# One block for the first attention's setup and first batch, with row maxima by 32-row matmuls

### What is the reference?

```python
def _L0_xattn_ref(query, key, value, Wq, bq, Wk, bk, Wv, bv, Wo, bo):
    ...
    Q = split_heads(query @ Wq + bq)
    K = split_heads(key @ Wk + bk)
    V = split_heads(value @ Wv + bv)
    scores = jnp.einsum('bhqd,bhkd->bhqk', Q, K) / jnp.sqrt(jnp.float32(D))
    attn = jax.nn.softmax(scores, axis=-1)
    ...
    return out @ Wo + bo
...
# second layer: the same, with masks over keys before the softmax
    attn = jnp.where(mask, attn, jnp.asarray(-100000000.0, attn.dtype))
    attn = jnp.where(pad_mask[:, None, None, :], attn, jnp.asarray(-100000000.0, attn.dtype))
...
x = x + _L0_xattn_ref(_layernorm(x, axis=-1), ctx_1024, ctx_1024, ...)
x = x + _L0_ffn_ref(_layernorm(x, axis=-1), ...)     # expert choice
x = x + _L1_xattn_ref(_layernorm(x, axis=-1), ctx_1024, ctx_1024, mask, pad_mask, ...)
x = x + _L1_ffn_ref(_layernorm(x, axis=-1), ...)     # zone mixture
```

### Which lines change?

The setup of the first layer becomes part of the block of its attention: x of batches 0 and 1 is loaded between the context and the weights, the norms of both come first on VectorE, and the values of the 16 batches are made between the steps of the first batch. The copies of the keys shrink to two heads' width (each 32-row group holds its own pair of heads), so the maxima are made by 32-row matmuls of 128 columns into four banks, half of the heads at a time; VectorE's reductions read the four banks at once. In the second layer the mask is added first, by four 512-column matmuls for each half of the heads, from a mask by rows (`mask_tok`) that VectorE writes for each batch. The new rows are turned after tile 2 instead of 1, the attention is turned ahead of the maxima, and POOL waits for the first normalised rows.

```diff
+        pool.tensor_tensor(half_sums[:, :], headmask[:, 0:HH // 2], headmask[:, HH // 2:HH], ALU.add).then_inc(made, 1)
+        pool.wait_ge(made, 8 + PAIR_ROWS)
+        pool.tensor_tensor(evenodd[:, :], half_sums[:, 0:2], half_sums[:, 2:4], ALU.add).then_inc(made, 1)
...
+    def load(sp, first_rows=None, more_rows=None):
+        sp.dma_start(ctx_in[:, :, :], w["ctx"].rearrange("(n p) d -> p n d", p=P)).then_inc(ctx_loaded, 16)
+        if first_rows:
+            first_rows()
+        sp.dma_start(wk[:, :, :], w["wk"].rearrange("(c p) d -> p c d", p=P)).then_inc(wk_loaded, 16)
+        if more_rows:
+            more_rows()
+        sp.dma_start(wv[:, :, :], w["wv"].rearrange("(c p) d -> p c d", p=P)).then_inc(wv_loaded, 16)
...
+            dve.tensor_scalar(kv["mask_rows"][:, :, :], rows32[:, :, :].bitcast(U8), BIG, -BIG, ALU.mult, ALU.add)
+            dve.tensor_scalar(kv["pad_rows"][:, :, :], pads32[:, :, :].bitcast(U8), BIG, -BIG, ALU.mult, ALU.add)
...
+def attention(nc, const, kv, psum, src, dst, dst_normed, dst_turned, logits_all, setup_of=None):
...
-        kb_hi, kb_lo = sc.sb("kb_hi", [P, 2, KC, HH, SK], F32R), sc.sb("kb_lo", [P, 2, KC, HH, SK], F32R)
+        kb_hi, kb_lo = sc.sb("kb_hi", [P, 2, KC, 2, SK], F32R), sc.sb("kb_lo", [P, 2, KC, 2, SK], F32R)
...
-            for b in range(3):
-                load(b, b % 2, b // 2)
+            if setup:
+                setup["load"](sp, lambda: load(0, 0, 0), lambda: load(1, 1, 0))
+            else:
+                for b in range(2):
+                    load(b, b, 0)
+            load(2, 0, 1)
...
+            def own_values(b, p):
+                pool.tensor_copy(v_cur[:, p, 0:NP * 2 * VW], kv["v"][:, bass.ds(b, 1), :, :].rearrange("p o j c -> p (o j c)")).then_inc(v_ready, 1)
 
             def input_side(b, p, half):
+                at_start = isinstance(b, int) and b == 0
                 after(pool, av_made, done(TT, b - 1, 0))
+                if at_start:
+                    pool.wait_ge(norm_in, TT)
+                    if setup:
+                        pool.wait_ge(setup["made"], setup["made_all"])
+                        pool.wait_ge(setup["k_out"], 2 * KC)
                 pool.sem_inc(passed, 1)
-                pool.tensor_copy(v_cur[:, p, 0:NP * 2 * VW], kv["v"][:, bass.ds(b, 1), :, :].rearrange("p o j c -> p (o j c)")).then_inc(v_ready, 1)
+                if not (at_start and setup):
+                    own_values(b, p)
 
                 after(pool, st_made, done(NP, b - 1, 0))
-                hm = const["headmask"][:, :].unsqueeze(2).to_broadcast([P, HH, SK])
-                for c in range(KC):
-                    for out, k in ((kb_hi, kv["kT_hi"]), (kb_lo, kv["kT_lo"])):
-                        cols = k[:, c, bass.ds(b * SK, SK)].bitcast(F32).unsqueeze(1).to_broadcast([P, HH, SK])
-                        pool.tensor_tensor(out[:, p, c, :, :], cols, hm, ALU.mult).then_inc(kb_ready, 1)
+                own = const["evenodd"][:, :].unsqueeze(1).unsqueeze(3).to_broadcast([P, KC, 2, SK])
+                for out, k in ((kb_hi, kv["kT_hi"]), (kb_lo, kv["kT_lo"])):
+                    cols = k[:, :, bass.ds(b * SK, SK)].bitcast(F32).unsqueeze(2).to_broadcast([P, KC, 2, SK])
+                    pool.tensor_tensor(out[:, p, :, :, :], cols, own, ALU.mult).then_inc(kb_ready, 1)
...
+            if setup:
+                pool.wait_ge(setup["v_out"], 2 * B)
+                own_values(0, 0)
...
-            def maxima(b, p, tiles):
-                if 0 in tiles:
+            def maxima(b, p, c):
+                if c == 0:
                     pe.wait_ge(q_hi, done(KC, b, KC))
-                    pe.wait_ge(kb_ready, done(2 * KC, b, 2 * KC))
+                    pe.wait_ge(kb_ready, done(2, b, 2))
                     after(pe, max_ready, b)
-                    after(pe, exp_done, done(NP, b - 1, PAIR_ROWS + 2))
+                    after(pe, exp_done, done(NP, b - 1, NP))
                     if masked:
-                        pe.wait_ge(mask_ready, b + 1)
-                for t in tiles:
-                    for c in range(KC):
-                        after(pe, s_taken, done(TT * KC, b, t * KC + c - 1))
-                        m = pe.matmul(psum[:, 2 + c, :], qT_hi[:, p, c, t * P:(t + 1) * P], kb_hi[:, p, c, :, :],
-                                      start=True, stop=not masked)
-                        if masked:
-                            m = pe.matmul(psum[:, 2 + c, :], mask_cur[:, p, t * P:(t + 1) * P], const["keysel"][:, :, :],
-                                          start=False, stop=True)
-                        m.then_inc(s_made, 1)
+                        pe.wait_ge(mask_ready, done(2, b, 2))
+                else:
+                    pe.wait_ge(s_taken, done(TT * KC, b, c * TT))
+                if masked:
+                    for j in range(PAIR_ROWS):
+                        pe.matmul(psum[:, 2 + j, :], const["ident16"][:, :],
+                                  mask_tok[:, p, :, :].unsqueeze(2).to_broadcast([P, TT, 2, SK]), start=True, stop=False)
+                for t in range(TT):
+                    for j in range(PAIR_ROWS):
+                        rows = slice(j * ROWS, (j + 1) * ROWS)
+                        m = pe.matmul(psum[:, 2 + j, t * P:(t + 1) * P], qT_hi[rows, p, c, t * P:(t + 1) * P],
+                                      kb_hi[rows, p, c, :, :], start=not masked, stop=not masked or t == TT - 1)
+                m.then_inc(s_made, 1)
...
                 if masked:
-                    for out, rows, heads in quarters:
-                        pe.matmul(out, const["keysel"][:, 0:2, :], mask_cur[:, p, :], start=False, stop=True).then_inc(st_made, 1)
+                    for j, (out, rows) in enumerate(quarters):
+                        keys = slice(j % 2 * SK, (j % 2 + 1) * SK)
+                        pe.matmul(out, const["keysel"][keys, :, :], mask_cur[keys, p, :], start=False, stop=True).then_inc(st_made, 1)
...
                 for t in range(TT):
                     weighted_values(b, p, t)
-                    if nxt:
-                        maxima(b + 1, 1 - p, [t])
-                    if t == 1 and there(b - 1):
+                    if t == 2 and there(b - 1):
                         if nxt:
                             pe.wait_ge(q_lo, done(KC, b + 1, KC))
                         else:
                             pe.wait_ge(a_lo, done(KC, b, 0))
                         turn_new(b - 1, 1 - p)
+                    if nxt and t % 2 == 0:
+                        maxima(b + 1, 1 - p, t // 2)
+                turn_attention(b)
                 if nxt:
                     turn_maxima(b + 1)
-                turn_attention(b)
                 if there(b - 1):
...
-            turn_input(0, 0)
-            queries(0, 0)
-            maxima(0, 0, range(TT))
-            turn_maxima(0)
+            def set_up_and_first():
+                pe.wait_ge(setup["ident_made"], 2)
+                setup["turn_context"](pe)
+                for i in range(2 * KC):
+                    setup["keys"](pe, i)
+                pe.wait_ge(setup["turned_twice"], KC)
+                turn_input(0, 0)
+                for b in range(0, 4):
+                    setup["values"](pe, b)
+                pe.wait_ge(setup["split_lo"], 1)
+                queries(0, 0)
+                for b in range(4, 8):
+                    setup["values"](pe, b)
+                maxima(0, 0, 0)
+                for b in range(8, 12):
+                    setup["values"](pe, b)
+                maxima(0, 0, 1)
+                for b in range(12, B):
+                    setup["values"](pe, b)
+                pe.wait_ge(cleared, 2)
+                turn_maxima(0)
+                pe.wait_ge(setup["made"], setup["made_all"])
+                pe.wait_ge(setup["split_lo"], 2)
+                pe.wait_ge(setup["small_loaded"], 5 * 16)
+
+            if setup:
+                set_up_and_first()
+            else:
+                pe.wait_ge(cleared, 2)
+                turn_input(0, 0)
+                queries(0, 0)
+                for c in range(KC):
+                    maxima(0, 0, c)
+                turn_maxima(0)
...
+            if setup:
+                setup["context_out"](act)
+                setup["high_parts"](act)
             input_hi(0, 0)
             queries_hi(0, 0)
...
+                pads = kv["pad_rows"][:, bass.ds(b, 1), :].to_broadcast([P, TT, SK])
+                dve.tensor_tensor(mask_tok[:, p, :, :], kv["mask_rows"][:, :, :], pads, ALU.min).then_inc(mask_ready, 1)
...
-            def maxima(b, tiles):
+            def maxima(b, c, tiles):
                 if 0 in tiles:
-                    after(dve, max_turned, b)
+                    if c == 0:
+                        after(dve, max_turned, b)
+                    dve.wait_ge(s_made, done(KC, b, c + 1))
                 for t in tiles:
-                    for c in range(KC):
```

(101 more changed lines are left out.)

19 lines of the change are left out of this document (9 added, 10 removed).

### What did one profiled run look like?

How to read it: one execution, slowest core, us unless ns; L and a number is a source line. 1 busy time by engine, 2 the same in 40 slices (tenths; PEclk the granted TensorE clock), 3 DMA queues, 4 the chain that set the end, 5 groups by cost and what they waited for, 6 DMA issues and landing times. The chain is left out here.

```text
span 2507.1 us, 39144 instructions
## 1 busy us (share of the span) xinstructions
PE 2249.2 (90%) x14482; PEld 1944.1 (78%) x14535; DVE 1466.9 (59%) x3129; ACT 861.7 (34%) x1210; POOL 466.0 (19%) x413
## 2 busy tenths in 40 slices
PE   5888888565899976999999599999999999999999
PEld 3777777543788874778777488888888888888888
DVE  5777777476454526776776586454545454444544
ACT  1444544202454422444444342222222222222222
POOL 3222222100666542222221230000000000000000
PEclk8999999775899997999999799999999999999999
DMA  2121211200444430211110310000000000000000
GB/s 72 35 67 50 75 50 59 73 5 13 117 99 93 70 36 32 68 59 50 67 59 35 130 39 26 26 26 26 26 26 26 26 26 26 26 26 26 24 11 9
DMA packets 109304, 114.83 MB, mean 46 GB/s; under 512 B 15440, under 2 KB 97936, under 8 KB 109200
## 3 DMA queue, kind: packets, MB, share of 16 engines
q1 hardware_dynamic: 96912, 96.29, 12.0%
q0 software_dynamic: 12288, 17.05, 4.1%
HBM read 62.72 MB, written 50.59 MB: 45 GB/s over the span
## 5 line engine op out<-in xcount | busy, mean ns | idle before, releaser
L1802 DVE TENSOR_TENSOR zmix_hid<-zmix_act_gate,psum 128x1024 f32<-128x1024 f32 x128 | 156.4, 1222 | 372.1 <-issue 347.0
L143 PE MATMUL psum<-zmix_wd_hi,zmix_hid_hi 128*128 128x256 f32 x1024 | 289.6, 283 | 2.2 <-DVE zmix_acc L1793 1.9
L145 PE MATMUL psum<-zmix_wd_hi,zmix_hid_lo 128*128 128x256 f32 x1024 | 289.8, 283 | 0.0
L144 PE MATMUL psum<-zmix_wd_lo,zmix_hid_hi 128*128 128x256 f32 x1024 | 289.7, 283 | 0.0
L1753 ACT ACTIVATE zmix_hid_hi<-zmix_hid 128x1024 fp32r<-128x1024 f32 x128 | 135.5, 1059 | 394.1 <-PE psum L145 282.4
L1745 ACT ACTIVATE zmix_act_gate<-psum 128x1024 f32<-128x1024 f32 x128 | 131.6, 1028 | 379.1 <-PE psum L145 379.1
L597 PEld LDWEIGHTS psum<-att_v_cur,att_probs 128*128 128x128 f32 x2048 | 247.3, 193 | 9.6 <-ACT att_probs L697 3.6
L597 PE MATMUL psum<-att_v_cur,att_probs 128*128 128x96 f32 x2048 | 247.1, 274 | 2.7 <-ACT att_probs L697 2.7
L1807 DVE TENSOR_TENSOR zmix_hid_lo<-zmix_hid,zmix_hid_hi 128x1024 fp32r<-128x1024 f32 x128 | 158.8, 1241 | 135.2 <-ACT zmix_hid_hi L1753 134.3
L1793 DVE SCALAR_TENSOR_TENSOR zmix_acc<-psum,zmix_weight,zmix_acc 128x256 f32<-128x256 f32 x512 | 211.7, 477 | 1.6 <-PE psum L145 1.6
L143 PE MATMUL psum<-zmix_xT_hi,zmix_wg_hi 128*128 128x512 f32 x512 | 201.9, 394 | 10.8 <-DVE zmix_xT_lo L1782 10.8
(11 more groups left out here) (282 smaller groups left out, 4704.0 us busy)
## 6 DMA issues: line engine op xcount, KB each, us to landing
x<-att_x_new SPq DMA_DIRECT2D x32, 512.0 KB, 2.9
att_x_in<-in_x SPq DMA_DIRECT2D x16, 512.0 KB, 3.8
rows<-att_normed_new SPq DMA_DIRECT2D x16, 512.0 KB, 3.0
att_x_in<-x SPq DMA_DIRECT2D x16, 512.0 KB, 3.9
turned<-att_newT SPq DMA_DIRECT2D x16, 512.0 KB, 2.8
zmix_xn<-turned SPq DMA_DIRECT2D x16, 512.0 KB, 4.5
zmix_acc<-x SPq DMA_DIRECT2D x16, 512.0 KB, 4.1
out_x<-zmix_acc SPq DMA_DIRECT2D x16, 512.0 KB, 3.2
```

Source lines behind the costliest of these rows:

```text
L143: pe.matmul(out, st_hi, mv_hi, start=first, stop=False)
L144: pe.matmul(out, st_hi, mv_lo, start=False, stop=False)
L145: return pe.matmul(out, st_lo, mv_hi, start=False, stop=last)
L1802: dve.tensor_tensor(hid[:, :, :], act_gate[:, :, :], psum[:, 2:4, :], ALU.mult).then_inc(up_out, 1)
```

### What were the times without the change?

| | us |
|---|---|
| median of 3 runs | 2517.88 (2516.51 to 2521.32) |
| the profiled execution: its time, its span | 2509.05, 2507.1 |
| PE busy over the span | 2249.2 (90%) |
| DVE, ACT, POOL busy over the span | 1466.9, 861.7, 466.0 |
| 0 to 68 us: PE, DVE, ACT, POOL busy | 36.09, 37.46, 9.85, 23.57 |
| 250 to 350 us (first attention): PE, DVE, POOL busy | 89.52, 73.82, 27.16 |
| 1150 to 1250 us (second attention): PE, DVE, POOL busy | 93.90, 71.14, 27.23 |

### Did it help?

The edit saved 2.4% of the run time.

The changed kernel took 2459.65 us in the median (before: 2517.2 us); the ratio is 0.976, 95% interval 0.9742 to 0.9778. One of its four executions fell in a slow state, at a mean granted clock of 0.822 instead of 0.955 (2616.58 us), and is left out of the ratio; the other three took 2453.73 to 2461.97 us, 2457.34 in the median. The profiled execution took 2457.34 us with a span of 2455.3 us. The profiled execution of the kernel before took 2509.05 us, 8 us under its median, so the traces lie closer together (51.8 us) than the medians (57.6 us).

A forecast was written before the change was run, and what follows sets the result against it. The prediction took a start where engines wait for one another and TensorE-paced attention batches as the bounds. 2518 less 21 (start), 25 (first layer) and 12 (second layer) gave 2460 us, range 2436 to 2488.

The forecast's parts named there:

- The start was to give 21 us: Start of the first attention: loading x during setup and early norms bring first scores from 69.03 to 46 to 48 us.
- The bank wait goes: First layer's batches: TensorE's 0.98 us wait at the second pair of maxima vanishes, as eight reductions have four banks.
- The 32 small matmuls: First layer's maxima: 32 matmuls of 128 columns run side by side, 0.9 to 1.8 us a batch against 2.2.
- Turning the attention first: First layer's batches: this 1.04 us of work hides part of the 1.52 us wait before the maxima are turned.
- 1.7 us a batch in the first layer: First attention's batches: total saving from maxima, bank wait and turning order, 25 us in 15 batches.
- 0.8 in the second: Second attention's batches: 0.8 us saved each, 12 us in all, with no bank wait and eight mask matmuls remaining.
- POOL's lighter work lies off the path: POOL's copies of the keys: it writes a quarter as much, with no gain in time counted.
- The other side: Batches of both attentions: small matmuls run serially, 3.5 to 4.2 us, and waits merely move; 2557 us, slower given 0.04.

### Why was the prediction right in its total and where its steps failed?

The forecast was 2460 us, in 2436 to 2488; the kernel took 2459.65 us against 2517.2 us. That the total is met this closely is partly luck: some terms were off, there were gains that had no term, and a loss of 6.5 us in the traces had none either.

The main cause of the gain is that TensorE stands still less, at the start and in the batches of both attentions, and not that its work became shorter: its busy time fell only from 2249.2 to 2240.3 us, the span by 51.8 us. Of these, 19.2 us are the start, 23.9 and 12.4 us the batches of the two attentions.

- *The start was to give 21 us, with VectorE as the longest engine left.* Right: the first scores moved from 69.03 to 49.88 us, 19.2 us. With the setup put back into a block of its own they came at 66.95 us and the kernel took 2470.81 us. Single traces tell this term to within some 5 us: with the same start, the first scores came between 46.15 and 50.67 us.
- *The bank wait goes, as the reductions have four banks.* Right as far as it goes, and a step was missing: the new rows. In the kernel before they were ready at 258.23 us and turned at 258.28 us, so the bank wait hid a wait for ScalarE. What frees the batch is four banks together with the order of the turns: the new rows turned a tile later, and the attention turned ahead of the maxima. With both of these put back to the old order and all the rest of the change the kernel took 2532.74 us, slower than before; with the new rows alone turned early again, 2486.48 us. With the wide maxima of before on two banks, in the new order, the first layer's batch took 24.47 us, on four 23.02 us; the change has 23.55 and the kernel before had 25.47 us.
- *The 32 small matmuls were to take 0.9 to 1.8 us where the wide ones take 2.2.* They take 1.2 us, in the range (the working given, a quarter of 0.41 us eight times or twice that, comes to 0.8 to 1.6), but this is the step that failed as a saving: a wide pair costs 0.39 us beyond the 16 products it follows (2.24 less 1.85 us from start to start), 1.56 us a batch, so only 0.36 us is saved. And with wide maxima on four banks the first layer's batch was 0.53 us shorter than in the change, and the kernel took 2448.76 us. The small ones do run side by side, 16 in 0.67 us. The Trainium skill, "TensorE: Matmul & The Clock Gate", section "The mechanism", states that weights for a row group that doesn't conflict are loaded ahead of matmuls in flight, so that tiles overlap; this trace agrees (16 small ones in 0.67 us, against 8 full transposes in 1.04).
- *Turning the attention first hides part of the 1.52 us before the maxima.* Right, but given no size: what is left is a wait of 0.81 us before the attention, so 0.7 us were hidden. The order was worth more than that, since with the maxima ahead TensorE waited 2.00 us in every batch of the changed form, and putting that back on top of the early new rows cost another 46 us (2486.48 to 2532.74 us).
- *In sum 1.7 us a batch in the first layer, 0.8 in the second.* Measured 1.92 and 0.90 us in a steady batch, 26.1 and 12.0 us over the 15 steps of each attention. The size was close; the reasons were not all there. The 1.7 us was chosen and not added up from its terms. In the second layer some 0.5 of the 0.90 us come from something that had no term: the mask products of the scores work on 64 rows instead of 128, and four take 0.53 instead of 0.87 us to the next start. With the old order of the turns the second layer's batch went back to 26.9 us, or to 28.5 where the clock fell.
- *POOL's lighter work lies off the path.* Wrong at the start of the second attention. VectorE's small operations lasted up to 2.26 us beside POOL's products, and their chain took 8.45 us; it takes 2.43 us in the change, and 4.57 us with POOL's wait for the first normalised rows taken out again. That is the whole fall of the way to the first transposes, from 17.5 to 11.4 us: the wait gave 2.2 us and POOL's lighter work 3.9. The Trainium skill, "SBUF — State Buffer", section "SBUF: two separate sides", calls the port pair that the two share "an exclusive lock, not a bandwidth split"; the trace agrees (a VectorE operation that takes 0.17 us alone lasted 2.26 us beside one of POOL's of 2.34 us). 3.1 of the 6.1 us went back there, as each half of the maxima is waited for as a whole (2.67 and 2.60 us) where nothing else fills the time.
- *The terms added to 58 us, the trace moved by 51.8.* The medians moved by 57.6 us; the profiled execution of the kernel before was 8 us under its median. Between the attentions, where the forecast had nothing, 6.5 us were lost in the traces, 4.7 of them in the first mixture, whose code is the same. From the first weights of its down products to the next block it took 279.1 us before and 283.8 us after, but 279.0 and 279.3 us in two variants of the changed kernel, with the setup apart and with the old order. TensorE's clock goes with it: behind stands of 2.42 and 1.98 us the granted clock was 0.66 in the mean of the next 5 us, where in the kernel before it stayed at 1.00 behind 2.43 and 2.10 us, and 3.7 of the 4.7 us are longer products (262.87 us busy instead of 259.17). Why the clock falls in one execution and not in another stays open.
- *The other side was to come from small matmuls one behind another, 2557 us.* They don't run so (16 in 0.67 us). A slower kernel can be had from this change all the same, by the order of the turns.

### What carries over to other kernels?

When a wait is to be removed, look which other event ends at the same moment: the next wait is there already. Here the whole change with the old order of the turns was slower than the kernel before (2532.74 us against 2516.51), and turning the new rows a tile later and the attention ahead of the maxima made it faster. Give reductions more banks before the products are reshaped; here the old wide products on four banks made a shorter batch (23.02 us) than the new small ones (23.55). And put a ready piece of TensorE's work ahead of a step that needs the last result of another engine.

### What was not expected of the hardware?

A stand of 1.6 to 1.8 us inside a batch cost more than itself: after it the granted clock fell from 1.00 to 0.66 in the mean of the next 5 us, with stretches at the lower of TensorE's two levels (1.2 instead of 2.4 GHz), and 16 products took 3.00 instead of 2.02 us. It came after some such stands and not after others of the same length: behind a stand of 1.64 us with the whole old order of the turns it fell, and behind one of 1.64 us with the new rows alone turned early it did not; in the first mixture it fell behind 2.42 us in the changed kernel and stayed at 1.00 behind 2.43 us in the kernel before. In the kernel before, TensorE stood 1.01 and 1.52 us in a batch and the granted clock was 1.00 from 250 to 350 us.
